# Feed-forward tiles of a decoder layer: row normalisations moved to ScalarE, x prepared three tiles ahead, gated rows turned between the next tile's products

### Which function is being tuned?

```python
x = _layernorm(x + attn(x))
x = _layernorm(x + xattn(x, ctx))           # x: 4 x 512 rows of 512
x = _layernorm(x + ffn(x))

def ffn(x):                                  # F = 2048
    h = bitlinear(x, w_gate_up)              # rows in int8 steps, weights -1, 0, 1
    a, b = split(h)
    return bitlinear(silu(a) * b, w_down)

def quant_act(x):
    scale = 127 / max(abs(x), axis=-1)
    return clip(round(x * scale), -128, 127) / scale

def layernorm(x):
    return (x - mean) / sqrt(var + 1e-5)
```

### Which lines change?

Both normalisations, x * rs - mean * rs, become a ScalarE instruction with a scale and a bias for each row; GpSimd computes the bias with two further small operations. The x of a tile is prepared three tiles ahead instead of two (three buffers `xiT`, four of `am2`), so tile 2 is prepared between the weight chunks. `y` has two buffers. TensorE turns the two halves of the gated rows of tile t after the product pairs j = 2 and j = 3 of tile t + 1, and not both after the last pair. The lists of VectorE and ScalarE are set in a new order.

```diff
 TensorE
-            two_tiles(0, True, False)
-            ... (per tile: gate_up(t + 1), all four pairs; then down(t): both turns of hb, turn_x(t + 2), down product)
+            for t in range(NT):
+                for j in range(4):
+                    if t + 1 < NT:
+                        gate_up(t + 1, (t + 1) % 2, j, False)
+                    if j in (2, 3):
+                        turn_h(t, j - 2)
+                if t + 2 < NT:
+                    turn_x(t + 2, t % 2)
+                down(t)
 ScalarE
+            def x_norm(t):
+                act.wait_ge(s["rstdX_ready"], t + 1)
+                act_f(x1[:, t, :], x1[:, t, :], ACT.Identity, scale=rsC[:, 0:1], bias=nbC[:, 0:1]).then_inc(s["xn_done"], 1)
+
+            def y_norm(t, par):
+                act.wait_ge(s["rstdY_ready"], t + 1)
+                if t >= 2:
+                    act.wait_ge(out_stored[par], 16 * (t // 2))
+                act_f(yo[:, par], y[:, par], ACT.Identity, scale=rsC[:, 1:2], bias=nbC[:, 1:2]).then_inc(s["yo_ready"], 1)
+
+            x_norm(0)
             for c in range(12):
                 act.wait_ge(s["tern_scaled"], c + 1)
                 act_f(tern(c), wch[:, c % NCH, :], ACT.Copy, bias=-INT_ROUND).then_inc(s["tern_int"], 1)
+                if c == 3:
+                    x_norm(1)
                 if c in (2, 6):
                     xi_out(c // 4, c // 4)
                 if c in (3, 7):
                     xt_out(c // 4, c // 4)
+                if c == 7:
+                    x_norm(2)
+                if c == 10:
+                    xi_out(2, 0)
...
-                    for j in range(4):
-                        hb_out(t, j, f)
-                    for j in range(4):
-                        if more:
-                            silu(t + 1, 1 - par, j)
-                        if j == 2 and not last:
-                            xi_out(t + 2, par)
-                    h_out(t, f)
-                    if not last:
-                        xt_out(t + 2, par)
+            for t in range(NT):
+                for j in range(4):
+                    if t + 1 < NT:
+                        silu(t + 1, (t + 1) % 2, j)
+                    if j == 1:
+                        for i in range(4):
+                            hb_out(t, i, t == 0)
+                        if t + 3 < NT:
+                            x_norm(t + 3)
+                    if j in (2, 3):
+                        h_out(t, j - 2)
+                if t + 2 < NT:
+                    xt_out(t + 2, t % 2)
+                if t + 3 < NT:
+                    xi_out(t + 3, (t + 1) % 2)
+                if t:
+                    y_norm(t - 1, (t - 1) % 2)
+            y_norm(NT - 1, 1)
 VectorE
             def x_prepare(t, par):
-                dve.wait_ge(s["rstdX_ready"], t + 1)
-                own.do(v.tensor_scalar(x1[:, t, :], x1[:, t, :], mvC[:, 0, 0:1], rsC[:, 0:1], ALU.subtract, ALU.mult))
-                own.sync()
-                v.memset(padC[:], 0.0)
+                dve.wait_ge(s["xn_done"], t + 1)
...
-            def y_out(t, par, stores):
-                dve.wait_ge(s["rstdY_ready"], t + 1)
-                if stores is not None:
-                    dve.wait_ge(out_stored[par], 16 * stores)
-                v.tensor_scalar(yo[:, par], y[:], mvC[:, 1, 0:1], rsC[:, 1:2], ALU.subtract, ALU.mult).then_inc(s["yo_ready"], 1)
...
                 if c == 4:
                     x_prepare(1, 1)
                     x_stats(2)
+                if c == 8:
+                    x_prepare(2, 0)
+                    x_stats(3)
...
-                    h_scales(t, par)
-                    for j in range(4):
-                        h_round(t, par, j, f)
-                    if not f:
-                        y_make(t - 1, 1 - par)
-                    for j in range(4):
-                        if more:
-                            h_make(t + 1, 1 - par, j)
-                        if j == 1 and not last:
-                            x_prepare(t + 2, par)
-                    if not f:
-                        stores = turn + (par - 1)
-                        y_out(t - 1, 1 - par, None if isinstance(turn, int) and stores == 0 else stores)
-                    if not last and not (isinstance(t, int) and t + 3 >= NT):
-                        x_stats(t + 3)
+            for t in range(NT):
+                h_scales(t, t % 2)
+                for j in range(4):
+                    if t + 1 < NT:
+                        h_make(t + 1, (t + 1) % 2, j)
+                    if j == 0:
+                        for i in range(4):
+                            h_round(t, t % 2, i, t == 0)
+                    if j == 1 and t:
+                        y_make(t - 1, (t - 1) % 2)
+                    if j == 2 and t + 3 < NT:
+                        x_prepare(t + 3, (t + 1) % 2)
+                if t + 4 < NT:
+                    x_stats(t + 4)
             y_make(NT - 1, 1)
-            y_out(NT - 1, 1, NT // 2 - 1)
 GpSimd
-            def deviation(slot, var, count, done):
+            def deviation(slot, var, count, used, done):
                 pool.wait_ge(var, count)
                 own.do(g.tensor_tensor(vC[:, slot:slot + 1], mvC[:, slot, 1:2], cst[:, 2, 0:1], ALU.add))
-                own.sync()
-                g.tensor_tensor(rsC[:, slot:slot + 1], vC[:, slot:slot + 1], cst[:, 4, 0:1], ALU.pow).then_inc(done, 1)
+                own.do(g.tensor_tensor(nmC[:, slot:slot + 1], mvC[:, slot, 0:1], cst[:, 5, 0:1], ALU.mult))
+                own.sync()
+                if count > 1:
+                    pool.wait_ge(used, count - 1)
+                own.do(g.tensor_tensor(rsC[:, slot:slot + 1], vC[:, slot:slot + 1], cst[:, 4, 0:1], ALU.pow))
+                own.sync()
+                g.tensor_tensor(nbC[:, slot:slot + 1], nmC[:, slot:slot + 1], rsC[:, slot:slot + 1], ALU.mult).then_inc(done, 1)
```

More of the change, by code:

```diff
@@ L177, in build @@
         wdn = sb(stC, "wdn", [P, FT, D], BF16)
-        y = sb(stC, "y", [P, D])
+        y = sb(stC, "y", [P, 2, D])
         xi = sb(stC, "xi", [P, D])
         xib = sb(stC, "xib", [P, D], BF16)
-        xiT = sb(stC, "xiT", [P, 2, KT, P], BF16)
+        xiT = sb(stC, "xiT", [P, 3, KT, P], BF16)
         hs = sb(stC, "hs", [P, 2, D])
@@ L188, in build @@
         am = sb(stC, "am", [P, 2, 2])
-        am2 = sb(stC, "am2", [P, 2, 4])
+        am2 = sb(stC, "am2", [P, 4, 4])
         bnC = sb(stC, "bnC", [P, 2, 6])
@@ L193, in build @@
         rsC = sb(stC, "rsC", [P, 2])
+        nmC = sb(stC, "nmC", [P, 2])
+        nbC = sb(stC, "nbC", [P, 2])
         padC = sb(stC, "padC", [P, 1])
@@ L212, in build @@
             xi_added xi_made xit_made xit_out gu_made silu_done h_made hr_added hb_ready ht_made ht_out dn_made y_ready
-            varX_ready varY_ready rstdX_ready rstdY_ready yo_ready""".split()
+            varX_ready varY_ready rstdX_ready rstdY_ready xn_done yo_ready""".split()
         s = {n: sem(n) for n in names}
@@ L618, in turn_x @@
                 ins.then_inc(s["xit_made"], 1)
-            def gate_up(t, par, first):
-                pe.wait_ge(s["xit_out"], t + 1)
-                for j in range(4):
[L623 to L646, removed]
+            def gate_up(t, par, j, first):
+                if j == 0:
+                    pe.wait_ge(s["xit_out"], t + 1)
+                for half in range(2):
+                    dst = bank[(2 * j + half) % 4]
+                    if j >= 2 or not first:
+                        if half == 0:
+                            pe.wait_ge(s["silu_done"], 4 * t + (j - 1))
+                        else:
+                            pe.wait_ge(s["h_made"], 4 * t + (j - 1))
+                    col = half * F + j * D
+                    for k in range(KT):
+                        ins = mm(dst[:], xiT[:, t % 3, k, :], wgu[:, k, col:col + D], start=(k == 0), stop=(k == KT - 1))
+                    ins.then_inc(s["gu_made"], 1)
@@ L647, in down, with turn_h @@
+            def turn_h(t, u):
+                pe.wait_ge(s["hb_ready"], 4 * t + 2 * u + 2)
+                if t:
+                    pe.wait_ge(s["ht_out"], 2 * t + (u - 1))
+                half = bank[4 + u][:, :].bitcast(BF16)
+                for c in range(8):
+                    ins = nc.tensor.transpose(half[:, c * P:(c + 1) * P], hb[:, (8 * u + c) * P:(8 * u + c + 1) * P], identb[:])
+                ins.then_inc(s["ht_made"], 1)
+            def down(t):
+                if t:
                     pe.wait_ge(s["y_ready"], t)
@@ L658, in _ @@
             pe.wait_ge(s["tern_made"], 8)
-            gate_up(0, 0, True)
+            for j in range(4):
+                gate_up(0, 0, j, True)
             pe.wait_ge(s["tern_made"], 12)
[L662 to L667, removed]
-            two_tiles(0, True, False)
-            for t2 in range(1, NT // 2 - 1):
-                two_tiles(t2 * 2, False, False)
-            two_tiles(NT - 2, False, True)
+            for t in range(NT):
```

(100 more changed lines are left out.)

### Where does the old version spend its time?

How to read it: one execution, slowest core, us unless ns; L and a number is a source line. 1 busy time by engine, 2 the same in 40 slices (tenths; PEclk the granted TensorE clock), 3 DMA queues, 4 the chain that set the end, 5 groups by cost and what they waited for, 6 DMA issues and landing times.

```text
span 1930.6 us, 32318 instructions
## 1 busy us (share of the span) xinstructions
PE 1790.4 (93%) x11024; PEld 1245.1 (64%) x11024; DVE 1525.8 (79%) x4964; ACT 1052.5 (55%) x2526; POOL 262.9 (14%) x361
## 2 busy tenths in 40 slices
PE   7999999448999999999999999999999999759987
PEld 3444444236877777877877877787787887424443
DVE  0175747487888888888898888888889888789997
ACT  1121211225667666776666666766677566566555
POOL 0000000011111112111111111211111111111110
PEclk9999999769999999999999999999999999979999
DMA  6000000201101110100101110111010000420000
GB/s 218 22 1 22 1 0 1 78 1 61 44 22 39 33 33 10 54 28 22 54 20 30 39 36 22 39 33 33 21 51 9 11 11 24 175 81 17 23 23 28
DMA packets 46209, 70.79 MB, mean 37 GB/s; under 512 B 3552, under 2 KB 26592, under 8 KB 45024
## 3 DMA queue, kind: packets, MB, share of 16 engines
q1 hardware_dynamic: 46048, 68.73, 10.7%
HBM read 63.47 MB, written 4.19 MB: 35 GB/s over the span
## 4 chain that ended last, share of the span: by engine, by line
PE 75%; DVE 16%; ACT 5%; issue 2%; DMA 1%; POOL 1%; DVEq 0%; POOLq 0%; ACTq 0%; SPq 0%
PE bank L354 17%; PE bank L410 16%; PE bank L464 10%; PE bank L512 9%; PE bank L549 5%; PE bank L476 5%; PE bank L585 3%; PE bank L470 3%; PE bank L443 3%; DVE am L1212 2%; PE bank L437 1%; ACT hb L877 1%; PE bank L632 1%; DVE hh L1207 1%; ACT hs L871 1%
## 5 line engine op out<-in xcount | busy, mean ns | idle before, releaser
L805 ACT ACTIVATE pr<-bank,nmx 128x512 f32<-128x512 f32 x256 | 175.2, 693 | 148.3 <-DVE nmx L1111 148.2
L512 PE MATMUL bank<-kT,qT 128*128 128x512 f32 x512 | 242.4, 596 | 0.7 <-ACT kT L756 0.7
L464 PE MATMUL bank<-prT,KV 128*128 128x256 f32 x1024 | 242.3, 379 | 0.5 <-ACT prT L680 0.4
L410 PE MATMUL bank<-whq,XQ 128*128 128x256 f16 x1024 | 234.7, 276 | 0.0
L410 PE MATMUL bank<-wlq,XQ 128*128 128x256 f16 x1024 | 234.5, 275 | 0.0
L464 PEld LDWEIGHTS bank<-prT,KV 128*128 128x128 f32 x1024 | 189.5, 190 | 52.5 <-issue 23.0
L1324 POOL TENSOR_TENSOR rdev<-gvar,cst 128x7 f32<-128x7 f32 x128 | 190.2, 1486 | 10.0
L793 ACT ACTIVATE yb<-bank,rsT 128x128 bf16<-128x128 f32 x512 | 146.7, 373 | 66.8 <-PE bank L470 66.8
L1111 DVE TENSOR_REDUCE nmx<-bank 128x1 f32<-128x512 f32 x256 | 167.1, 681 | 8.7 <-PE bank L512 5.2
L1322 POOL TENSOR_TENSOR gvar<-mvB,geps 128x7 f32<-128x7 f32 x128 | 27.3, 214 | 1046.0 <-DVE mvB L1046 1046.0
L680 ACT ACTIVATE prT<-bank 128x512 f32<-128x512 f32 x256 | 153.1, 617 | 13.3 <-PE bank L549 13.3
(11 more groups left out here) (163 smaller groups left out, 3447.5 us busy)
## 6 DMA issues: line engine op xcount, KB each, us to landing
wst<-in_wcat SPq DMA_DIRECT2D x24, 512.0 KB, 4.0
wpst<-in_wproj SPq DMA_DIRECT2D x8, 1024.0 KB, 5.3
wa<-in_wgu SPq DMA_DIRECT2D x32, 256.0 KB, 2.6
wch<-in_wgu SPq DMA_DIRECT2D x8, 1024.0 KB, 13.2
xT<-in_xT SPq DMA_DIRECT2D x4, 1024.0 KB, 5.3
x<-in_x SPq DMA_DIRECT2D x4, 1024.0 KB, 12.1
wkx<-in_wkvx SPq DMA_DIRECT2D x8, 512.0 KB, 5.0
wa<-in_wdn SPq DMA_DIRECT2D x32, 128.0 KB, 2.6
```

The lines of the kernel that those rows point to most:

```text
L410: ins = mm(dst, XQ[:, c, k, b * S + j * P:b * S + (j + 1) * P], w, start=(k == 0 and m == 0), stop=(k == KT - 1 and m == 1))
L464: mm(OB[:, 0:2 * P], KV[:, n % 2, t, P:2 * P], prT[:, st % 2, t, :, :].rearrange("p h s -> p (h s)"), start=(t == 0), stop=(t == ST - 1))
L512: mm(SB_[h][:], qT[:, h, st * P:(st + 1) * P], kT[:, :], start=True, stop=True).then_inc(s["scores_made"], 1)
L805: act_f(pr[:, h, :], SB_[h][:], ACT.Exp, bias=nmx[:, st, h:h + 1], accum_out=su[:, st, h:h + 1]).then_inc(s["exp_done"], 1)
```

### What were the times without the change?

| | |
|---|---|
| time, median of 3 | 1931.26 us (1930.96 to 1931.54) |
| the profiled execution's own time | 1932.42 us |
| its span | 1930.6 us |
| TensorE busy in the span | 1790.4 us (93%) |
| VectorE busy | 1525.8 us (79%) |
| ScalarE busy | 1052.5 us (55%) |
| GpSimd busy | 262.9 us (14%) |
| 1752 to 1872 us (whole tiles): TensorE / VectorE / ScalarE busy | 108.56 / 109.09 / 69.45 us of 120 |

### What did the forecast say?

VectorE was taken to bound the feed-forward tile, TensorE close behind: 13.07 to 11.85 us, 1.2 us for each of 15 intervals, about 18 us; less 4.5 and 0.7 given back, net 13: 1918 us, 8 in 10 between 1910 and 1927.

### Faster or slower?

New time over old: 0.9899, so faster.

| | before | after |
|---|---|---|
| time, median | 1931.4 us | 1911.87 us (1910.32 to 1913.6) |
| ratio, 95% interval | | 0.9899 (0.9882 to 0.9916) |
| the profiled execution's own time / span | 1932.42 / 1930.6 us | 1911.54 / 1908.4 us |
| one row maximum of the gated rows to the next, whole tiles | 13.07 us | 11.48 us |

What follows compares the result with a forecast made beforehand.

Steps and rivals of the forecast that it cites:

- VectorE bounded the tile: Feed-forward stage: VectorE sets the 13.07 us from one row maximum to the next, with only 0.69 us of waiting.
- preparing x earlier: VectorE's list: x prepared a tile earlier removes most of the 0.69 us wait; with 1.08 us of normalisations gone, 11.3 us.
- both engines then tie each other at 11.85 us: Feed-forward tile: VectorE and TensorE stand near 11.3 to 11.9 us, their lists tied to each other; interval taken as 11.85 us.
- it needs about 11.9 us: TensorE's need in one tile, given its one large wait of 1.18 us ahead of the down product.
- The cost of tying the lists: The lists tie both engines, since four roundings and a normalisation now precede the third Silu; interval taken as 11.85 us.
- The 15 intervals: Between the tiles' row maxima: 1.2 us gained for each of 15 intervals, about 18 us.
- What is given back: Ahead of the first tile 4.5 us lost, by ScalarE's later conversions and tile 2's preparation; at the end 0.7 us.
- GpSimd's two further steps: End of the kernel: the last tile ends with two more GpSimd steps, costing 0.7 us.
- The way to a slower kernel: ScalarE's order delays the third Silu; interval stays 13 us, 5 us given back: 1936 us. Slower by over 0.2%: 0.07.

### Why was the prediction right, and where its size came from?

The forecast was 1918 us, between 1910 and 1927; measured were 1911.87 us, near the lower end. Direction and main mechanism held, VectorE's list as the bound that the change shortens; the gain was half as large again (19.5 us by the medians against 13).

**The cause.** TensorE and VectorE each go round their list once a tile, and the longer round, with the waits in it, sets the interval from one tile's row maximum of the gated rows to the next. Three parts of the change were tried in all eight combinations: the normalisations on VectorE or ScalarE; the turns of the gated rows both behind the last product pair, or one of them between the pairs; the old order of the lists, or the new one with x prepared three tiles ahead.

| normalisations on | turns | order | interval, us | what set it |
|---|---|---|---|---|
| VectorE | behind | old | 13.07 | VectorE with its waits |
| VectorE | between | old | 13.07 | VectorE with its waits |
| ScalarE | behind | old | 12.17 | TensorE with its wait for the copy of the turned rows; VectorE close behind |
| VectorE | behind | new | 12.17 | TensorE with that wait |
| VectorE | between | new | 12.08 | VectorE, no wait |
| ScalarE | between | old | 12.22 | VectorE with its waits |
| ScalarE | behind | new | 12.17 | TensorE with that wait |
| ScalarE | between | new | 11.48 | TensorE, no wait |

The rule gave 12.2 us for the order alone before that was run, and 12.17 were measured. It does not say by itself how long the waits for ScalarE are: for normalisations and turns with the old order 12.0 or 11.5 us were forecast, and 12.22 measured.

The main cause of the 19.5 us is that VectorE's round of 13.07 us was cut to at most 11.15 us (0.33 us of its 11.48 is waiting), by the two normalisations and, about as much, by the order that ends its waits for ScalarE. TensorE's round was the next in length, 12.17 us, and the turns between the products cut it to 11.48, which is now the interval. The normalisations alone and the order alone bring 0.90 us each, the turns alone nothing; any two stop at 12.08 to 12.22 us; only the three together reach 11.48.

**That VectorE bounded the tile: right.** The forecast read that from the short waiting time in its list. With the turns between the products as the only change, TensorE's wait of 1.18 us ahead of the down product vanished and the kernel took 1932.58 us, no less than before.

**That preparing x earlier removes most of VectorE's wait of 0.69 us, and its list then takes 11.3 us: right, and a little too little.** It took at most 11.15 us. The new order also ended a wait that no line of the trace marks. Before, the first Silu stood behind four roundings on ScalarE, which held VectorE up by about 0.2 us: 0.28 us passed between the starts of two instructions that stand 0.10 us apart without the wait. With the new order and the turns between the products, but the normalisations still on VectorE, the interval was 12.08 us, 0.99 less than before.

**That both engines then tie each other at 11.85 us: the step that failed.** It rested on "it needs about 11.9 us" for TensorE, found as 13.07 - 1.18, the interval less the one large wait. TensorE's list without any wait measured 11.48 us. The other 0.4 us had two sources. From the first gate product to the first turn, 32 products took 7.12 us before (1808.64 - 1801.52); after, in two parts, they take 5.18 + 1.73 = 6.91 us. The 0.2 us fit waits that no matmul carries but the weight loads of these products do; waits between 1760 and 1880 us in the kernel before (columns: engine, line, what released it, us in total, times, longest):

```profile
PEld bank L632 <- ACT hs L871: 5.2, 9, 0.9
...
PEld bank L632 <- DVE hh L1207: 2.8, 9, 0.3
```

So the products waited for ScalarE's Silu and VectorE's multiplication, most of it under matmuls still running; that the 0.2 us are these waits is read from the marks, no run isolated it. And the four turns of x took 0.40 us ahead of a wait, but 0.23 us from their start to that of the down product when that follows at once: the end of the last matmul, another 0.17 us, no longer shows. The cost of tying the lists, which was to hold the interval above both floors, was 0.33 us of waiting on VectorE, and it cost nothing, since TensorE's list takes the 11.48 us without a wait of its own.

**The 15 intervals: 18 us forecast, 25.7 measured.** 1.59 us instead of 1.2 us for each gives 23.9. The rest is nearly all in the first two intervals, which took 14.05 and 13.39 us before and 11.32 and 11.29 us after.

**What is given back: right in size, only in part by the path named.** 4.5 us were forecast ahead of the first Silu and 4.4 measured; with the normalisations alone this stretch grew by 1.1 us, with the new order and x three tiles ahead alone by 3.0. The forecast had ScalarE's conversions of the weight chunks bound the stretch, started late. Before, ScalarE converted the last four chunks in 7.30 us without a pause; after, it waits 1.96 us among them for VectorE, and VectorE has waited 1.87, 0.80 and 1.29 us for ScalarE's normalised x. The two engines hold each other up there. The end of the kernel grew by 0.6 us where 0.7 were forecast for GpSimd's two further steps; in the last tile these take about 0.4 us, and the normalisation itself 0.81 us on ScalarE where it took 0.55 on VectorE.

**The way to a slower kernel, that ScalarE's order holds the third Silu back: it did not come to pass.** The wait exists, 0.33 us, and costs nothing, as said above. ScalarE is busy for 8.85 of 11.48 us. A second way would have been a table load at each switch between Silu and the normalisation. The trace has one load at the first Silu and none at the 32 normalisations. The Trainium skill, "ScalarE: Activation LUTs", section "Table sets: the hidden batching unit", says that cheap functions such as identity are in every set; the trace agrees, with that one load of 1.28 us.

### What carries over to other kernels?

When two engines go round in step, write down each one's round with its waits and without; the longer round is the interval, and a part that shortens only the other one measures as nothing until its partner is there. Do not take an interval less its largest marked wait for an engine's floor: short waits inside a stream and the end of the last instruction ahead of a wait are in it, 0.4 us of 11.9 here. And look at which entry of an in-order list stands ahead of the one that the bounding engine waits for: moving two Silu ahead of four roundings, and the rounding of x off the last Silu, was worth 0.90 us a tile by itself, as much as moving the two normalisations.

### What was not expected of the hardware?

GpSimd's small operations took several times as long while VectorE scaled the weight chunks. Timeline of GpSimd after, ahead of the first tile and then among the tiles:

```profile
1688.91 1.14 POOL L1351 TENSOR_TENSOR vC<-mvC,cst 128x1 f32<-128x1 f32 x1 [3.48 <-DVE mvC L1190]
1690.01 0.65 POOL L1352 TENSOR_TENSOR nmC<-mvC,cst 128x1 f32<-128x1 f32 x1
1690.73 1.71 POOL L1356 TENSOR_TENSOR rsC<-vC,cst 128x1 f32<-128x1 f32 x1
1692.52 1.13 POOL L1358 TENSOR_TENSOR nbC<-nmC,rsC 128x1 f32<-128x1 f32 x1
...
1790.91 0.19 POOL L1351 TENSOR_TENSOR vC<-mvC,cst 128x1 f32<-128x1 f32 x1 [2.94 <-DVE mvC L1190]
1791.05 0.19 POOL L1352 TENSOR_TENSOR nmC<-mvC,cst 128x1 f32<-128x1 f32 x1
1791.32 0.55 POOL L1356 TENSOR_TENSOR rsC<-vC,cst 128x1 f32<-128x1 f32 x1
1791.95 0.19 POOL L1358 TENSOR_TENSOR nbC<-nmC,rsC 128x1 f32<-128x1 f32 x1
```

From the start of the first to the end of the fourth it is 4.74 us in the first stretch and 1.23 us in the second. In the first stretch VectorE ran `tensor_scalar` over 128x2048 values, of 1.28 and 0.69 us each, and each of the four operations of GpSimd ended within 0.06 us behind the end of one of them; in the second VectorE was in its row maximum of 2.25 us. Earlier in the same stretch, while VectorE waited for x, the last two operations of a chain took 0.60 and 0.19 us. The Trainium skill, "SBUF — State Buffer", section "Who interferes with whom", says that the two engines share a pair of ports which one of them holds for a whole instruction, that `tensor_scalar` can take it and `tensor_reduce` never does on this chip; the rows fit that, though no run here isolated it.

The view of the chain that ended last misleads in the kernel after. Among the tiles it follows GpSimd, as these pieces show (start, length, what):

```profile
1791.32 0.56 POOL rsC L1356
1792.14 6.03 issue
1798.62 0.56 POOL rsC L1356
1799.44 2.91 issue
```

GpSimd waited for VectorE's statistics for 97.4 us between 1760 and 1880 us, and the list of waits in that stretch has none for GpSimd, so it set nothing; the engine without a wait, TensorE, is the one to look at.
